# A Haar wavelet mixer in front of cross-attention: transform and inverse as matmuls with a matrix of 1, -1 and 0

### What does this kernel compute?

```python
def _L0_attn_ref(query, W_qkv, b_qkv, W_out, b_out, weight_q, weight_v):
    qkv = query @ W_qkv.T + b_qkv
    q = qkv[..., :D].reshape(B, L, H, Dh).transpose(0, 2, 1, 3)
    v = qkv[..., 2 * D:].reshape(B, L, H, Dh).transpose(0, 2, 1, 3)
    cq = _haar_wavedec(q, M)      # 3 levels along the sequence: e, o -> (e + o), (e - o), each / sqrt(2)
    cv = _haar_wavedec(v, M)
    prod = []
    for j in range(M):
        prod.append(cq[j] * weight_q[None, :, j, None, :] * (cv[j] * weight_v[None, :, j, None, :]))
    prod.append(cq[M] * cv[M])
    a = prod[0]
    for d in prod[1:]:
        a = _haar_idwt_step(a, d)
    out = a.transpose(0, 2, 1, 3).reshape(B, L, D)
    return out @ W_out.T + b_out

x = _layernorm(x + _L0_attn_ref(x, ...))
x = _layernorm(x + _L0_xattn_ref(x, ctx, ...))   # 16 batches of 256 queries, 1601 keys
x = _layernorm(x + _L0_ffn_ref(x, ...))
```

### What was edited?

The 128 x 128 matrix `haar`, built by GpSimd from the identity, holds the three levels of sums and differences of a tile. The transposes of x become matmuls with it, so that the projections give bands at once. ScalarE scales the four bands of q out of PSUM in four activations; VectorE multiplies them with the bands of v, read from PSUM, in two operations. The output weights are applied to the product (`weigh_out`, into the bank of q), ScalarE copies that (`copy_z`), and one more matmul with the transposed matrix makes the inverse transform in `finish`. The loads of x move to `next_x`. The declarations of the new semaphores are left out here.

```diff
@@ -247,13 +247,11 @@
         bias_q, bias_v, bias_o, eps = carve(1), carve(1), carve(P), carve(1)
         xin = [carve(TT, P) for _ in range(2)]
         xT = [carve(CH) for _ in range(2)]
-        qv = [carve(2, CH) for _ in range(2)]
-        a1, d1 = carve(2, CH // 2), carve(2, CH // 2)
-        a2, d2 = carve(2, CH // 4), carve(2, CH // 4)
-        a3, d3 = carve(2, CH // 8), carve(2, CH // 8)
-        p0, p1, p2, p3 = carve(CH // 8), carve(CH // 8), carve(CH // 4), carve(CH // 2)
-        r1, r2 = carve(CH // 4), carve(CH // 2)
+        haar, haar_T, pairs, quads = carve(P), carve(P), carve(P // 2), carve(P // 4)
+        b8_q, b8_v = carve(1), carve(1)
+        q_bands = [carve(TT, P) for _ in range(2)]
         mixed = [carve(CH) for _ in range(2)]
+        z_sb = carve(CH)
         stats, mv, std, rstd, offset = carve(TT, 6), carve(TT, 2), carve(TT), carve(TT), carve(TT)
         based = [carve(TT, P) for _ in range(2)]
         summed_x = [carve(TT, P) for _ in range(2)]
@@ -613,6 +614,15 @@
             pool.wait_ge(zeroed, 1)
             pool.affine_select(out=ident[:, :], in_=ident[:, :], compare_op=ALU.not_equal, fill=1.0,
                                base=0, pattern=[[-1, P]], channel_multiplier=1).then_inc(made, 1)
+            pool.wait_ge(made, 1)
+            pool.tensor_tensor(pairs, ident[:, 0::2], ident[:, 1::2], ALU.add).then_inc(haar_made, 1)
+            pool.tensor_tensor(haar[:, P // 2:], ident[:, 0::2], ident[:, 1::2], ALU.subtract).then_inc(haar_made, 1)
+            pool.wait_ge(haar_made, 2)
+            pool.tensor_tensor(quads, pairs[:, 0::2], pairs[:, 1::2], ALU.add).then_inc(haar_made, 1)
+            pool.tensor_tensor(haar[:, P // 4:P // 2], pairs[:, 0::2], pairs[:, 1::2], ALU.subtract).then_inc(haar_made, 1)
+            pool.wait_ge(haar_made, 4)
+            pool.tensor_tensor(haar[:, 0:P // 8], quads[:, 0::2], quads[:, 1::2], ALU.add).then_inc(haar_made, 1)
+            pool.tensor_tensor(haar[:, P // 8:P // 4], quads[:, 0::2], quads[:, 1::2], ALU.subtract).then_inc(haar_made, 1)
             pool.memset(ones[:, :], 1.0).then_inc(made, 1)
             pool.memset(eps, EPS).then_inc(made, 1)
             pool.memset(eps2[:, :], EPS).then_inc(set_up, 1)
@@ -809,15 +819,27 @@
                 u = c % 2
                 act.wait_ge(xT_ready, c + 1)
                 act.activation(xT[u], wav_x[:, :], ACT.Copy).then_inc(xT_copied, 1)
-                if c + 2 < CHUNKS:
-                    act.wait_ge(based_ready, c + 1)
-                    load_x(c + 2)
+
+            def next_x(c):
+                if c < CHUNKS:
+                    act.wait_ge(based_ready, c - 1)
+                    load_x(c)
+
+            def bands(c):
+                q, out = wav_q[:, :].rearrange("p (t k) -> p t k", t=TT), q_bands[c % 2]
                 if c == 0:
-                    act.wait_ge(wav_loaded, 16 * 8)
-                act.wait_ge(qv_ready, c * 2 + 1)
-                act.activation(qv[u][:, 0, :], wav_q[:, :], ACT.Identity, bias=bias_q).then_inc(qv_copied, 1)
-                act.wait_ge(qv_ready, c * 2 + 2)
-                act.activation(qv[u][:, 1, :], wav_v, ACT.Identity, bias=bias_v).then_inc(qv_copied, 1)
+                    act.wait_ge(wav_step, 6)
+                act.wait_ge(cq_ready, c + 1)
+                act.activation(out[:, :, 0:P // 8], q[:, :, 0:P // 8], ACT.Identity, scale=coef[:, 0:1], bias=b8_q)
+                act.activation(out[:, :, P // 8:P // 4], q[:, :, P // 8:P // 4], ACT.Identity, scale=coef[:, 1:2])
+                act.activation(out[:, :, P // 4:P // 2], q[:, :, P // 4:P // 2], ACT.Identity, scale=coef[:, 2:3])
+                act.activation(out[:, :, P // 2:], q[:, :, P // 2:], ACT.Copy, scale=ROOT_HALF ** 3).then_inc(qv_copied, 1)
+
+            def copy_z(c):
+                act.wait_ge(z_ready, c + 1)
+                if c:
+                    act.wait_ge(wav_ready, c)
+                act.activation(z_sb, wav_q[:, :], ACT.Copy).then_inc(z_copied, 1)
 
             def root(c):
                 act.wait_ge(var_ready, c + 1)
@@ -849,12 +871,20 @@
                     act.dma_start(dst, src).then_inc(wav_loaded, 16)
                 act.wait_ge(made, 3)
                 project(0)
+                next_x(2)
+                bands(0)
                 load_mask(0)
                 project(1)
+                next_x(3)
+                bands(1)
                 for c, jobs in enumerate(CHUNK_JOBS):
                     if c + 2 < CHUNKS:
                         project(c + 2)
+                    copy_z(c)
+                    if c + 2 < CHUNKS:
+                        bands(c + 2)
                     root(c)
+                    next_x(c + 4)
                     for name in jobs:
                         if name == "q":
                             act.wait_ge(b_ready, 2)
@@ -1065,39 +1095,17 @@
                 dve.sem_inc(y2_ready, 1)
 
             def wavelet(c):
-                u, at = c % 2, c * 16 + 3
-                q = qv[u]
-                dve.wait_ge(qv_copied, c * 2 + 2)
-                dve.wait_ge(wav_step, at)
-                dve.tensor_tensor(a1[:, :, :], q[:, :, 0::2], q[:, :, 1::2], ALU.add).then_inc(wav_step, 1)
-                dve.tensor_tensor(d1[:, :, :], q[:, :, 0::2], q[:, :, 1::2], ALU.subtract).then_inc(wav_step, 1)
-                dve.wait_ge(wav_step, at + 1)
-                dve.tensor_tensor(a2[:, :, :], a1[:, :, 0::2], a1[:, :, 1::2], ALU.add).then_inc(wav_step, 1)
-                dve.tensor_tensor(d2[:, :, :], a1[:, :, 0::2], a1[:, :, 1::2], ALU.subtract).then_inc(wav_step, 1)
-                dve.wait_ge(wav_step, at + 3)
-                dve.tensor_tensor(a3[:, :, :], a2[:, :, 0::2], a2[:, :, 1::2], ALU.add).then_inc(wav_step, 1)
-                dve.tensor_tensor(d3[:, :, :], a2[:, :, 0::2], a2[:, :, 1::2], ALU.subtract).then_inc(wav_step, 1)
-                dve.scalar_tensor_tensor(out=p3, in0=d1[:, 0, :], scalar=ROOT_HALF ** 3, in1=d1[:, 1, :],
-                                         op0=ALU.mult, op1=ALU.mult).then_inc(wav_step, 1)
-                dve.wait_ge(wav_step, at + 4)
-                dve.scalar_tensor_tensor(out=p2, in0=d2[:, 0, :], scalar=coef[:, 2:3], in1=d2[:, 1, :],
-                                         op0=ALU.mult, op1=ALU.mult).then_inc(wav_step, 1)
-                dve.wait_ge(wav_step, at + 6)
-                dve.scalar_tensor_tensor(out=p1, in0=d3[:, 0, :], scalar=coef[:, 1:2], in1=d3[:, 1, :],
-                                         op0=ALU.mult, op1=ALU.mult).then_inc(wav_step, 1)
-                dve.scalar_tensor_tensor(out=p0, in0=a3[:, 0, :], scalar=coef[:, 0:1], in1=a3[:, 1, :],
-                                         op0=ALU.mult, op1=ALU.mult).then_inc(wav_step, 1)
-                dve.wait_ge(wav_step, at + 10)
-                dve.tensor_tensor(r1[:, 0::2], p0, p1, ALU.add).then_inc(wav_step, 1)
-                dve.tensor_tensor(r1[:, 1::2], p0, p1, ALU.subtract).then_inc(wav_step, 1)
-                dve.wait_ge(wav_step, at + 12)
-                dve.tensor_tensor(r2[:, 0::2], r1, p2, ALU.add).then_inc(wav_step, 1)
-                dve.tensor_tensor(r2[:, 1::2], r1, p2, ALU.subtract).then_inc(wav_step, 1)
-                dve.wait_ge(wav_step, at + 14)
-                dve.tensor_tensor(mixed[u][:, 0::2], r2, p3, ALU.add).then_inc(wav_step, 1)
-                dve.tensor_tensor(mixed[u][:, 1::2], r2, p3, ALU.subtract).then_inc(wav_step, 1)
-                dve.wait_ge(wav_step, at + 16)
-                dve.sem_inc(mixed_ready, 1)
+                q, out = q_bands[c % 2], mixed[c % 2].rearrange("p (t k) -> p t k", t=TT)
+                v = wav_v.rearrange("p (t k) -> p t k", t=TT)
+                dve.wait_ge(qv_copied, c + 1)
+                dve.wait_ge(cv_ready, c + 1)
+                if c >= 2:
+                    dve.wait_ge(z_ready, c - 1)
+                dve.scalar_tensor_tensor(out=out[:, :, 0:P // 8], in0=v[:, :, 0:P // 8], scalar=b8_v, in1=q[:, :, 0:P // 8],
+                                         op0=ALU.add, op1=ALU.mult)
+                dve.tensor_tensor(out[:, :, P // 8:], v[:, :, P // 8:], q[:, :, P // 8:], ALU.mult).then_inc(mixed_ready, 1)
+                dve.wait_ge(mixed_ready, c + 1)
+                dve.sem_inc(cv_read, 1)
 
             def statistics(c):
                 u = c % 2
@@ -1160,6 +1168,13 @@
                 dve.wait_ge(wav_step, 1)
                 dve.tensor_scalar(coef[:, 0:2], w_c[:, 0:2], ROOT_HALF ** 9, None, ALU.mult).then_inc(wav_step, 1)
                 dve.tensor_scalar(coef[:, 2:3], w_c[:, 2:3], ROOT_HALF ** 6, None, ALU.mult).then_inc(wav_step, 1)
+                dve.tensor_scalar(b8_v, bias_v, 8.0, None, ALU.mult).then_inc(wav_step, 1)
+                dve.tensor_scalar(b8_q, bias_q, 8.0, None, ALU.mult).then_inc(wav_step, 1)
+                dve.wait_ge(wav_step, 5)
+                dve.tensor_tensor(b8_q, b8_q, coef[:, 0:1], ALU.mult).then_inc(wav_step, 1)
+                dve.wait_ge(haar_turned, 1)
```

(54 more changed lines are left out.)

### Where does the old version spend its time?

The page is one execution under the profiler, slowest core; times in us unless marked ns, Lnnn a source line. Parts: engine busy times, 40 slices in busy tenths (PEclk is TensorE's granted clock), DMA queues, the critical chain, the costliest instruction groups (busy, mean ns, idle before and its releaser), DMA issues.

```text
span 2070.2 us, 43591 instructions
## 1 busy us (share of the span) xinstructions
PE 1940.9 (94%) x15754; PEld 756.5 (37%) x15754; DVE 1726.5 (83%) x3001; ACT 1396.9 (67%) x2606; POOL 1510.5 (73%) x718
## 2 busy tenths in 40 slices
PE   5569999999999999999999999999999998899998
PEld 2323333333333333333333333333333322466766
DVE  6868888888888989898989898989898986688886
ACT  3447777777777777777777777777777776444443
POOL 1229898989898989898989898989898988300000
PEclk8769999999999999999999999999999999999999
DMA  4332232322222232323232323232322220000000
GB/s 124 103 94 70 69 88 74 84 77 80 79 79 81 77 83 75 83 75 84 74 85 73 85 73 85 73 85 73 85 74 67 74 69 22 9 11 21 11 11 11
DMA packets 112510, 142.37 MB, mean 69 GB/s; under 512 B 19117, under 2 KB 89214, under 8 KB 112302
## 3 DMA queue, kind: packets, MB, share of 16 engines
q1 hardware_dynamic: 85896, 76.94, 15.8%
q10 hardware_dynamic: 25766, 60.60, 8.6%
q0 software_dynamic: 640, 2.10, 0.3%
HBM read 76.82 MB, written 6.29 MB: 40 GB/s over the span
## 4 chain that ended last, share of the span: by engine, by line
PE 70%; ACT 15%; DVE 7%; issue 4%; SPq 1%; DMA 1%; ACTq 0%; POOL 0%; DVEq 0%; POOLq 0%
PE x_ps_o L1435 28%; PE x_ps_s L1418 11%; ACT x_weights L887 10%; PE x_ps_r L1402 6%; PE x_ps_r L1674 5%; PE x_ps_s L1666 4%; PE x_ps_r L1492 3%; DVE x_top L991 2%; PE x_ps_r L1501 2%; PE x_ps_r L1510 2%; PE x_ps_r L1525 2%; PE x_ps_r L1496 2%; ACT x_neg L782 1%; ACT x_ps_g L803 1%; DVE x_nat L1341 1%
## 5 line engine op out<-in xcount | busy, mean ns | idle before, releaser
L683 POOL TENSOR_TENSOR x_weights<-x_weights,x_gate_T 128x1024 f32<-128x1024 f32 x576 | 1352.1, 2372 | 213.3 <-ACT x_weights L887 210.8
L887 ACT ACTIVATE x_weights<-x_ps_s 128x512 f32<-128x512 f32 x1664 | 904.7, 597 | 415.1 <-PE x_ps_s L1418 405.7
L991 DVE TENSOR_REDUCE x_top<-x_ps_r 128x2 f32<-128x800 f32 (+1 forms) x1024 | 989.2, 988 | 201.3 <-PE x_ps_r L1402 182.4
L1435 PE MATMUL x_ps_o<-x_weights,x_values 128*32 128x512 f32 x6656 | 890.7, 607 | 8.8 <-ACT x_o_sb L793 4.4
L1402 PE MATMUL x_ps_r<-x_k_aug,x_q_aug 57*128 57x400 bf16 (+1 forms) x2048 | 338.7, 338 | 16.7 <-DVE x_top L991 15.6
L1418 PE MATMUL x_ps_s<-x_q_aug,x_k_aug 60*128 60x256 bf16 x3328 | 327.0, 275 | 23.2 <-ACT x_weights L887 10.8
L1418 PEld LDWEIGHTS x_ps_s<-x_q_aug,x_k_aug 60*128 60x128 bf16 x3328 | 102.3, 94 | 639.1 <-ACT x_weights L887 508.0
L1223 DVE TENSOR_TENSOR x_weights<-x_weights,x_ps_g 128x1024 f32<-128x1024 f32 x256 | 310.2, 1212 | 14.2 <-ACT x_weights L887 7.1
L1435 PEld LDWEIGHTS x_ps_o<-x_weights,x_values 128*32 128x32 f32 x6656 | 133.7, 108 | 197.5 <-issue 123.8
L1341 DVE SCALAR_TENSOR_TENSOR x_nat<-x_ps_r,x_nat 128x128 f32<-128x128 f32 x480 | 134.7, 345 | 49.0 <-PE x_ps_r L1674 40.1
L1402 PEld LDWEIGHTS x_ps_r<-x_k_aug,x_q_aug 57*128 57x128 bf16 x2048 | 99.9, 94 | 157.3 <-DVE x_top L991 88.1
(11 more groups left out here) (200 smaller groups left out, 1613.2 us busy)
## 6 DMA issues: line engine op xcount, KB each, us to landing
x_k_aug<-x_k_part SPq DMA_DIRECT2D x896, 52.0 KB
x_nat<-in_mask_BxSxS_ik_dram ACTq DMA_DIRECT2D x16, 1601.0 KB, 6.6
x_nat<-in_fside_BxSxS_dram ACTq DMA_DIRECT2D x16, 1601.0 KB, 7.2
x_keys<-in_ctx_dram SPq DMA_DIRECT2D x16, 768.0 KB
x_q_aug<-x_q_part SPq DMA_DIRECT2D x224, 32.0 KB
x_q_aug<-x_top_part SPq DMA_DIRECT2D x192, 2.0 KB
x_dram<-x_weights ACTq DMA_DIRECT2D x8, 256.0 KB, 2.6
x_x_q<-x_dram SPq DMA_DIRECT2D x16, 128.0 KB, 2.2
```

Source lines behind the costliest of these rows:

```text
L683: pool.tensor_tensor(w[:, :, 0:SQ], w[:, :, SQ:], gate_T[:, t, :].unsqueeze(1).to_broadcast([P, HG, SQ]), ALU.mult)\
L887: act.activation(w[:, 2 * e:2 * e + 2, SQ:], ps_s[e][:, :].rearrange("p (h q) -> p h q", h=2), ACT.Exp).then_inc(exp_ready, 1)
L991: dve.tensor_reduce(top4[:, :, :].rearrange("p (e i) h -> p e i h", e=2)[:, :, j * QT + qt, part], bank_pair(m)[:, :, 0:PART[part]], AX_X, ...
L1435: last = pe.matmul(ps_o[32 * j:32 * j + 32, :], values[u][:, t, (DH + 1) * h:(DH + 1) * h + 32], ring(u, g, t)[:, place, :], start=(t == 0 ...
```

### What were the times without the change?

| what | value |
|---|---|
| time, median of 3 | 2072.63 us |
| the profiled execution | 2071.94 us, span 2070.2 us |
| busy share of the span: TensorE / VectorE / ScalarE / GpSimd | 94% / 83% / 67% / 73% |
| 75 to 90 us: TensorE busy / VectorE busy / granted clock | 8.75 us / 13.86 us / 0.83 |
| 90 to 110 us: TensorE busy / VectorE busy / granted clock | 11.74 us / 15.75 us / 0.62 |
| 110 to 130 us: TensorE busy / VectorE busy / granted clock | 12.83 us / 16.82 us / 0.55 |
| 170 to 190 us (main loop): TensorE busy / granted clock | 19.44 us / 1.00 |

### What did the forecast say?

The prediction took VectorE's wavelet to set the pace late in the first 120 us, with most of the saving becoming a wait for TensorE. Chunk gains less losses were put at net about 3 us won: 2069 us, range 2060 to 2079.

### What happened to the run time?

Change in run time: -0.34%.

The changed kernel takes 2063.75 us (median of 7 runs, 2062.20 to 2069.17) against 2072.63 us before (7 runs, 2068.96 to 2074.28): 0.9966 of the time, 95% interval 0.9956 to 0.9976, 8.9 us won. The profiled execution took 2062.91 us with a span of 2061.2 us, 9.0 us less than the span before.

A forecast was written before the change was run, and what follows sets the result against it.

The forecast's parts named there:

- the side that was forecast: Whole kernel: faster, given chance 0.41, against 0.33 for within 0.2% and 0.26 for slower.
- VectorE sets the pace late in the first 120 us: Before the main loop: wavelet holds VectorE 5.1 us a chunk, some 41 us over eight; some 4 a chunk go.
- most of this turns into a wait for TensorE: Before the main loop: TensorE's takeover costs 3.5 to 4 us a chunk against the 4 saved on VectorE.
- the row of output weights, copy and inverse: Each chunk before the main loop: weights 1.7 us, ScalarE's copy 0.7, inverse 1.0 to 1.8, while VectorE waits.
- Net about 3 us won: Before the main loop: what is left after gains and losses in the chunks, giving 2069 us.
- 1 to 2 us won in the first chunk: First chunk, where two wavelets run one after the other before the first sum: 1 to 2 us won.
- 0 to 1.5 in each of the four last: Four last chunks: 0 to 1.5 us won each if TensorE is granted more than 0.62 of its clock.
- 1 lost in each of two: Two chunks where ScalarE waits for the projection behind the inverse: about 1 us lost each.
- 2 in the last: Last chunk before the main loop: 2 us lost, because nothing covers its inverse.
- the clock on which 0 to 1.5 us a chunk rested: Four last chunks: TensorE, busier than 11.74 of 20 us, might be granted more than 0.62 of its clock.
- TensorE's own price: Each chunk before the main loop: new transposes about 1.3 us more, new inverse about 1.8, at the lowered clock.
- time won before the main loop moves the whole rest: Main loop starts when the split maxima reach SyncE at 118.8 us; time won before that moves everything after.

### Why was the prediction right, and where it was not?

The measured 2063.75 us lie in the range of 2060 to 2079 us, on the side that was forecast. But the gain does not come from the sum that was forecast: that the number and the side came right is luck. **Main cause:** the change takes 108 instructions out of VectorE's program ahead of the loop over the experts, and at its new place VectorE no longer stands idle at each jump back to this loop's start. Before, it stood 2.99 and 2.90 us for nothing at the first instruction of the loop's second and third round, and a queue that carries instructions moved 10 packets in these rounds, one of them in each idle time; after, it stood 0.42 and 0.40 us and the queue moved none. The changed kernel with 108 idle increments (semaphore increments for which nobody waits), which put the loop back to its old place, took 2072.86 us, as the kernel before did (ratio 1.0004, interval 0.9994 to 1.0013), with 2.90 and 2.99 us of the same idle time. With 256 of them, and the loop 256 instructions further on, it took 2065.56 us, without that idle time. That VectorE waits there for its instructions to be fetched again is argued from the packets; that the place decides is shown. It does not make the whole gain in every kernel: the kernel before, with its loop moved to the same later place by 148 increments, lost the idle time too and won 3.9 us (2068.88 us), not 8.9.

**That VectorE sets the pace late in the first 120 us, and is rid of some 4 us a chunk:** right. Its wavelet fell from 5.1 to 0.8 us a chunk, its busy time in the first 120 us from 88.2 to 51.0 us.

**That most of this turns into a wait for TensorE:** right, and it was all of it, but only in part for the reason given, the row of output weights, copy and inverse. VectorE waits 48.6 us over the eight chunks for the matmul before its sum. With the inverse and its copy left out it still waits 41.6 us there: 36.7 in the first six chunks, where the changed kernel waits 36.0, and 4.9 in the last two, where it waits 12.6. So the inverse and its copy are paid in the last two chunks, and without them the main loop's first maxima were ready at 111.8 us instead of 120.2. In the first six chunks another thing holds VectorE, which the prediction did not have: in TensorE's new program the projection of v for the chunk two ahead stands in front of the chunk's last matmul. It waits for a copy that ScalarE makes only behind the norm and the store of the previous chunk (18.0 us in all). The copy before the inverse stands in ScalarE's program behind the same norm and store, so which of the two would hold VectorE alone is open; no run put the projection back behind the last matmul.

**"Net about 3 us won" ahead of the main loop:** this step failed. The maxima reached SyncE at 120.2 us, not 118.8: 1.4 us were lost. The prediction's own terms (1 to 2 us won in the first chunk, 0 to 1.5 in each of the four last, 1 lost in each of two and 2 in the last) add up to between 3 us lost and 4 won, with the middle at 0.5, so 3 stood near their upper end. The first chunk's sum came 3.8 us earlier (24.46 and 28.22 us), more than the 1 to 2 us forecast, and at the sixth chunk 3.3 us of lead were there (82.81 and 86.08). The last two chunks gave it back. The term that was mis-sized is ScalarE's copy, taken as 0.7 us in a row with the matmuls. The copy takes 0.61 us, but it stands in ScalarE's program behind the norm and the store of the previous chunk, 1.65 and 0.37 us. In the last chunk it began 1.0 us after the output weights were done. There VectorE idles 7.1 us, where 3.4 stood before: 3.7 us lost (the inverse 2.1, the copy 0.6, its wait 1.0), where 2 were forecast. And the clock on which 0 to 1.5 us a chunk rested went the other way: 0.50 instead of 0.62 at 90 to 110 us, with TensorE busy 13.1 us instead of 11.7. TensorE's own price was put too high: the new transposes cost 0.6 us more a chunk (10.1 us against 5.3 over eight), not 1.3, and the inverse 1.5 (12.1 us over eight), not 1.8.

**That time won before the main loop moves the whole rest:** it was not put to the test by the change, which won none. With the inverse and its copy left out, the profiled execution still had 8.0 us of its lead of 8.4 at the end of attention (1775.45 and 1783.50 us) and 5.5 at the end of the kernel, yet the median was only 2.6 us lower.

**What was not seen at all:** a stage 1.7 ms further on, in no line of the change. The rows to find it stood in the trace of before: 6.1 us of VectorE's idle time in the experts' stage put down to issue, in three waits.

The rest of the gain is less sure. Of the 9.0 us by which the profiled executions differ, 1.7 us lie ahead of the experts' loop, most of them in two groups of matmuls that ran 0.45 and 0.43 us faster. Inside the loop 7.3 us were won: the idle time explains 5.1 us (2.99 and 2.90 against 0.42 and 0.40). The other 2.2 came while TensorE's granted clock was lower, 0.95, 0.96 and 0.91 at 1910 to 1930, 1930 to 1950 and 1950 to 1970 us before, where it was 1.00 after. That the idle time brought the clock down is not shown, and the other traces speak against it: the clock fell in all three other kernels without the idle time, to 0.92 at 1910 to 1930 us with 256 increments. Over the loop these three took 203.0 to 203.7 us, the changed kernel 200.0, and the two kernels with the idle time 207.3 and 210.5. What the new wavelet is worth by itself is open. With the loop at its old place the new kernel took 2072.86 us and the old one 2072.76: nothing. With both loops at the same later place the new one took 2065.56 us and the old one, padded with 148 increments, 2068.88. The ranges overlap there, but nine of the ten runs of the old kernel are slower than five of the six of the new, so some 3 us may belong to the new division of the work when the loop lies well; why there alone, no run shows.

### What carries over to other kernels?

A change that makes an engine's program longer or shorter moves every loop behind it, and a loop's place can be worth more than the change. So compare the traces over their whole length before a gain is put down to the edited lines, and put the old place back with idle instructions to see what the edit itself is worth. When work is taken off one engine, write down the whole row of instructions that each new hand-over stands behind on the engine that takes it: in the last two chunks here a copy of 0.6 us held TensorE for 1.6, because a norm and a store came first. Do the same for work that only changed its place: with the inverse left out, a projection that had been moved in front of the last matmul still made it wait for a copy that it does not read.

### What was not expected of the hardware?

At the jump back to the start of a loop of 300 instructions VectorE stood idle 2.9 to 3.0 us when the loop began at its instruction 2736, and 0.40 to 0.43 us when it began at 2628 or 2884. The Trainium skill's page "Runtime: NRT & Kernel Launch", section Instruction fetch mechanics, gives the rule that such a jump waits for a fetch when its target has left the two blocks that are held. The traces agree in so far as an instruction queue moved 83 packets in the two kernels with the loop at 2736 and 72 to 74 in the four others. By blocks of 256 counted from the program's first instruction the loop lies in two blocks at all three places, so the rule as it stands does not say why 2736 is the slow one; no run here settles it. The page gives no cost for the wait in microseconds; the 2.9 us are from these runs.
